# Loading eight groups' target places at once on VectorE, and two turning PSUM banks for spilled edges in two layers of a graph network

### What does this kernel compute?

```python
def _rgcn_layer(h, W, src, dst, rel, norm, activation):
    t = jnp.einsum('nd,rdo->rno', h, W)
    msg = t[rel, src] * norm
    agg = jax.ops.segment_sum(msg, dst, num_segments=N_NODES)   # 6250 nodes, 128 features
    ...
# L0: three such layers (relu, relu, none); then layer norm of x + result
# L1: one layer, msg = sigmoid(gate[src, rel] + gate_bias[rel]) * (x @ weight[rel])[src]
h = jax.ops.segment_sum(msg, dst, num_segments=n_nodes) + bias
...
x = _layernorm(x + _L0_gnn_ref(x, src, dst, edge_type_8, edge_weight1, ...), axis=-1)
x = _layernorm(x + _L1_gnn_ref(x, ..., src, dst, edge_type_5), axis=-1)
```

### What was edited?

The node numbers of eight groups are read into eight registers by one call at the head of every four steps, without the check at run time that they lie in range; every second spilled window takes its place from the same registers, the others are read singly, also without that check. In the first two layers the spilled edges are summed in bank 6 and bank 1 by turns, and TensorE waits for the add before last instead of the last one; the other layers go on with bank 6 alone. VectorE's wait for a batch's codes moves behind the first add of the batch, and TensorE waits at the start of the first layer until the preparation's use of bank 1 is over.

```diff
+        window_ps = [banks[:, 6, :], banks[:, 1, :]]
...
+        def window_of(layer, k):
+            return window_ps[k % 2 if layer < 2 else 0]
+
+        def window_free(layer, i, u):
+            first = isinstance(i, int) and i == 0
+            if layer >= 2:
+                return adds_before(layer, i, u) + (0 if first and u == 0 else 1)
+            if u >= 2:
+                return adds_before(layer, i, u - 2) + (0 if first and u == 2 else 1)
+            return 0 if first else adds_before(layer, i - 1, STEPS - 2) + 1
...
-            def add_spill(layer, i, k, count):
-                start = dve.value_load(base_row[0:1, bass.ds(i * BG + SUPER * k, 1)], min_val=0, max_val=N_NODES - 1)
+            def first_nodes(i, g, groups):
+                _, starts = nc.values_load_multi_w_load_instructions(
+                    base_row[0:1, bass.ds(i * BG + g, groups)], engines=[mybir.EngineType.DVE],
+                    min_val=0, max_val=N_NODES - 1,
+                    skip_runtime_bounds_check_because="it is a node number that the edges name as their target")
+                return starts
+
+            def add_spill(layer, i, k, count, start):
...
-                nc.vector.tensor_tensor(at, at, window[:, 0:SWIN], ALU.add).then_inc(added, 1)
+                nc.vector.tensor_tensor(at, at, window_of(layer, k)[:, 0:SWIN], ALU.add).then_inc(added, 1)
...
-            def add_group(layer, i, g, count):
-                start = dve.value_load(base_row[0:1, bass.ds(i * BG + g, 1)], min_val=0, max_val=N_NODES - 1)
+            def add_group(layer, i, g, count, start):
...
+                    start = starts[4] if u % 4 == 0 else first_nodes(i, SUPER * k, 1)[0]
+                    add_spill(layer, i, k, adds_before(layer, i, u), start)
...
+            def last_starts(i, u):
+                if u >= 4:
+                    return first_nodes(i, u // 4 * 8 - 8, 8)
+                return None if isinstance(i, int) and i == 0 else first_nodes(i - 1, 24, 8)
...
-                dve.wait_ge(codes_loaded[now], uses(layer, half, par) * 16 + 16)
                 for u in range(STEPS):
+                    if u % 4 == 0:
+                        starts = last_starts(i, u)
                     if u % 2 == 0:
-                        add_before(layer, i, u)
+                        add_before(layer, i, u, starts)
+                    if u == 0:
+                        dve.wait_ge(codes_loaded[now], uses(layer, half, par) * 16 + 16)
...
-                    wait(pe, added, adds_before(layer, i, u) + (0 if first else 1))
+                    wait(pe, added, window_free(layer, i, u))
...
-                    nc.tensor.matmul(window[:, 0:SWIN], gathered[:, a % RING, :], spill_hot[k % 2][:, q, :],
+                    nc.tensor.matmul(window_of(layer, k)[:, 0:SWIN], gathered[:, a % RING, :], spill_hot[k % 2][:, q, :],
...
+                if layer == 0:
+                    pe.wait_ge(spill_ready, BATCHES)
```

More of the change, by code:

```diff
@@ L1258, in add_spill @@
                 at = sums[:, bass.ds(start, SWIN)]
-                nc.vector.tensor_tensor(at, at, window[:, 0:SWIN], ALU.add).then_inc(added, 1)
-            def add_group(layer, i, g, count):
-                o = g // 8
-                start = dve.value_load(base_row[0:1, bass.ds(i * BG + g, 1)], min_val=0, max_val=N_NODES - 1)
+                nc.vector.tensor_tensor(at, at, window_of(layer, k)[:, 0:SWIN], ALU.add).then_inc(added, 1)
+            def add_group(layer, i, g, count, start):
                 if g % 8 == 0:
-                    dve.wait_ge(w_done, batch(layer, i) * 4 + (o + 1))
+                    dve.wait_ge(w_done, batch(layer, i) * 4 + (g // 8 + 1))
                 wait(dve, added, count)
@@ L1268, in add_group, with add_before @@
                 nc.vector.tensor_tensor(at, at, w_ps[:, g % 8 * WIN:(g % 8 + 1) * WIN], ALU.add).then_inc(added, 1)
-            def add_before(layer, i, u):
+            def add_before(layer, i, u, starts):
                 if u >= 2:
-                    add_spill(layer, i, u // 2 - 1, adds_before(layer, i, u))
+                    k = u // 2 - 1
+                    start = starts[4] if u % 4 == 0 else first_nodes(i, SUPER * k, 1)[0]
+                    add_spill(layer, i, k, adds_before(layer, i, u), start)
@@ L1274, in add_before, with add_groups @@
                 elif not (isinstance(i, int) and i == 0):
-                    add_spill(layer, i - 1, SB - 1, adds_before(layer, i, u))
-            def add_groups(layer, i, u):
+                    add_spill(layer, i - 1, SB - 1, adds_before(layer, i, u), starts[4])
+            def add_groups(layer, i, u, starts):
                 count = adds_before(layer, i, u) + (1 if u % 2 == 0 else 0)
-                for a in range(4 if u % 4 < 2 else 0):
+                for a in range(4 if u % 4 < 2 and starts else 0):
@@ L1281, in add_groups @@
                     if u >= 4:
-                        add_group(layer, i, u // 4 * 8 - 8 + u % 4 * 4 + a, count + a)
-                    elif not (isinstance(i, int) and i == 0):
-                        add_group(layer, i - 1, 24 + u * 4 + a, count + a)
+                        add_group(layer, i, u // 4 * 8 - 8 + u % 4 * 4 + a, count + a, starts[u % 4 * 4 + a])
+                    else:
+                        add_group(layer, i - 1, 24 + u * 4 + a, count + a, starts[u * 4 + a])
+            def last_starts(i, u):
+                if u >= 4:
+                    return first_nodes(i, u // 4 * 8 - 8, 8)
+                return None if isinstance(i, int) and i == 0 else first_nodes(i - 1, 24, 8)
@@ L1301, in body @@
                         find_spills(layer, i, now, u // 2 + 1)
-                    add_groups(layer, i, u)
+                    add_groups(layer, i, u, starts)
                     if final:
@@ L1330, in hybrid_layer @@
                 count = adds_before(layer, BATCHES, 0)
-                add_spill(layer, BATCHES - 1, SB - 1, count)
+                starts = first_nodes(BATCHES - 1, 24, 8)
+                add_spill(layer, BATCHES - 1, SB - 1, count, starts[4])
                 for g in range(24, BG):
-                    add_group(layer, BATCHES - 1, g, count + g - 23)
+                    add_group(layer, BATCHES - 1, g, count + g - 23, starts[g - 24])
                 for j in range(4):
@@ L1601, in sum_spills @@
                     pe.wait_ge(spill_hot_ready, batch(layer, i) * SB + (k + 1))
-                    first = isinstance(i, int) and i == 0 and u == 0
-                    wait(pe, added, adds_before(layer, i, u) + (0 if first else 1))
+                    wait(pe, added, window_free(layer, i, u))
                 for q in ((0, 1, 2), (3, 4))[u % 2]:
```

### What did one profiled run look like?

How to read it: one execution, slowest core, us unless ns; L and a number is a source line. 1 busy time by engine, 2 the same in 40 slices (tenths; PEclk the granted TensorE clock), 3 DMA queues, 4 the chain that set the end, 5 groups by cost and what they waited for, 6 DMA issues and landing times. The chain is left out here.

```text
span 6936.0 us, 128029 instructions
## 1 busy us (share of the span) xinstructions
PE 4916.9 (71%) x32615; PEld 4280.6 (62%) x32615; DVE 3184.7 (46%) x8619; ACT 2402.8 (35%) x7489; POOL 2720.1 (39%) x2761
## 2 busy tenths in 40 slices
PE   4655557877778777777787766666666677777776
PEld 2333347766767676766676666656666476666675
DVE  8999974333334343333343333333333344444444
ACT  1111123333334333333343344443444433333332
POOL 0000015544445454444453533333334254444443
PEclk7666678899899888888887877777777687777777
DMA  2111136656556565565665544444444355555554
GB/s 56 40 41 41 40 98 187 184 176 183 176 179 199 161 185 178 175 181 173 182 187 154 166 130 135 132 137 131 135 132 142 102 176 153 158 152 155 152 159 108
DMA packets 698864, 993.97 MB, mean 143 GB/s; under 512 B 137689, under 2 KB 463608, under 8 KB 698136
## 3 DMA queue, kind: packets, MB, share of 16 engines
q1 hardware_dynamic: 568056, 707.96, 31.6%
q0 software_dynamic: 87104, 178.43, 12.1%
q10 hardware_dynamic: 42976, 99.56, 4.3%
HBM read 596.92 MB, written 385.44 MB: 142 GB/s over the span
## 5 line engine op out<-in xcount | busy, mean ns | idle before, releaser
L675 POOL DMA_INDIRECT gathered<-table,rows_now x2720 | 2691.4, 989 | 3358.8 <-PE banks L1607 2208.1
L1584 PE MATMUL banks<-code_hot,tiles 128*128 128x128 f32 x8704 | 1524.7, 330 | 494.4 <-DVE code_hot L1214 252.2
L1584 PEld LDWEIGHTS banks<-code_hot,tiles 128*128 128x128 f32 x8704 | 1340.6, 235 | 523.5 <-issue 270.0
L1268 DVE TENSOR_TENSOR sums<-sums,banks 128x16 f32 x2176 | 373.5, 172 | 2023.2 <-DVE sums L1268 949.5
L1607 PE MATMUL banks<-spill_hot,gathered 128*128 128x64 f32 x5440 | 871.0, 298 | 590.0 <-DVE sums L1259 406.3
L900 ACT ACTIVATE g_out<-banks,scales 128x128 f32<-128x128 f32 x3264 | 930.7, 369 | 906.3 <-PE banks L1563 840.6
L1607 PEld LDWEIGHTS banks<-spill_hot,gathered 128*128 128x128 f32 x5440 | 823.6, 222 | 638.1 <-DVE sums L1259 433.9
L908 ACT ACTIVATE acc_sb<-banks 128x256 f32<-128x256 f32 x1088 | 422.0, 388 | 1209.2 <-PE banks L1584 1207.1
L1406 PE MATMUL banks<-wbuf,h_t 128*98 128x384 f32 (+2 forms) x1408 | 703.8, 590 | 61.7 <-ACT rows_out L801 26.7
L1214 DVE TENSOR_TENSOR code_hot<-iota,codes 128x512 f32<-128x512 f32 x1088 | 743.0, 683 | 5.2 <-issue 5.2
L1563 PE MATMUL banks<-h_odd,src_hot 98*128 98x128 f32 (+1 forms) x4352 | 728.9, 321 | 1.6 <-issue 1.0
(11 more groups left out here) (162 smaller groups left out, 3194.9 us busy)
## 6 DMA issues: line engine op xcount, KB each, us to landing
fetched_rows<-g_out SPq DMA_DIRECT2D x1088, 256.0 KB
tiles<-fetched_rows SPq DMA_DIRECT2D x1088, 256.0 KB
src_line<-cell_src SPq DMA_DIRECT2D x272, 392.0 KB
table<-rows_out ACTq DMA_DIRECT2D x192, 392.0 KB
gathered<-table,rows_now POOLq DMA_INDIRECT x2720, 3.4
table<-rows_out ACTq DMA_DIRECT2D x64, 245.0 KB
res<-in_x SPq DMA_DIRECT2D x126, 49.0 KB
h_odd<-hrow ACTq DMA_DIRECT2D x64, 49.0 KB
```

The source lines that it names most:

```text
L675: nc.gpsimd.indirect_dma_start(gathered[:, s, :], None, tables[layer % 2][0:NPAD * R0, :], bass.IndirectOffsetOnAxis(ap=rows_now[now][:, k ...
L1268: nc.vector.tensor_tensor(at, at, w_ps[:, g % 8 * WIN:(g % 8 + 1) * WIN], ALU.add).then_inc(added, 1)
L1584: last = nc.tensor.matmul(acc[:, at:at + CODES], tiles[:, u % TILES, a, :], code_hot[u % 2][:, a, :], start=(a % 2 == 0), stop=(a % 2 == 1))
```

### How long did it take before?

| | before |
|---|---|
| median of 3 runs | 6942.19 us (6941.6 to 6946.93) |
| the profiled execution, its own time | 6937.83 us |
| span of its profile | 6936.0 us |
| mean granted TensorE clock | 0.803 of full speed |
| TensorE matmul busy | 4916.9 us (71% of the span) |
| TensorE weight load busy | 4280.6 us (62%) |
| VectorE busy | 3184.7 us (46%) |
| ScalarE busy | 2402.8 us (35%) |
| GpSimd busy | 2720.1 us (39%) |

### What happened to the run time?

Faster: a run takes 18.6% less time than it did.

The changed kernel took 5647.9 us (median; 5640.05 to 5656.17) against 6941.9 us: a ratio of 0.814, 95% interval 0.812 to 0.816, 1294 us less. The forecast was 6400 us, in a range of 6180 to 6680.

A forecast was written before the change was run, and what follows sets the result against it. The prediction took TensorE as the engine the others follow, mostly waiting for VectorE, which its adds make late. About 490 us of waits and 50 us of clock gave 6942 - 540 = 6400 us, range 6180 to 6680.

The forecast's parts named there:

- VectorE's removed time: Group adds in every four steps: places held in registers take 4.4 us off VectorE, 272 x 4.4 = 1.2 ms in all.
- Only what TensorE waits for counts: Four layers: of VectorE's 1.2 ms less, only the part that TensorE stands waiting for shortens the kernel.
- three quarters of 658 us: TensorE's waits for VectorE before spilled matmuls (406.3 us) and tile sums (252.2 us): about 490 us of them go.
- The clock, 50 us: TensorE's matmuls: standing still less often, TensorE holds its clock better (mean 0.803 before), some 50 us less.
- The second bank: Spilled sums in two layers: takes the add off TensorE's way even where VectorE is late; no size of its own.
- The strongest other side: Load of eight ahead of `code_hot` costs some 5 us, 1 us reaching TensorE per four steps: 7210 us; slower, chance 0.04.

### Why the forecast had the way right and the size wrong

**The main cause.** The gain is the time between VectorE's adds. One add followed the next after 0.93 us, of which it worked 0.17; the rest was reading the place (0.31 us), checking it (0.19 us of register work and a 0.02 us assertion) and the short register steps around them. After the change it is 0.30 us. With the eight reads in registers and only one bank the kernel took 5637.5 us, all of the gain of 1294 us; with the second bank and the old reads it took 6908.3 us, 0.45% under before. With two banks and each place read singly ahead of its add, but without the check, the adds stood 0.64 us apart and the time was 6174.6 us. The records of one read before, by line of the helper (op, times, ns at least/median/most):

```profile
L1263 DVEq FUSED_REGOPS  x3352: 57/190/190, 1036.7 to 6919.8; - x198
L1263 DVEq TENSOR_LOAD <-base_row x2176: 296/307/1855, 1036.3 to 6919.4; - x198
L1263 DVEq SEQ_ASSERT  x2176: 23/23/23, 1036.9 to 6920.0; - x198
```

**VectorE's removed time: right.** The forecast took 4.4 us off VectorE in every four steps, from an estimated 0.25 us for one add and 1 us for a read of eight, 272 x 4.4 = 1.2 ms in all. The traces give 0.30 us and 0.60 us: 8 x (0.93 - 0.30) - 0.60 = 4.4 us. That the sum came out so well is luck: eight adds were put 0.4 us too short and the read of eight 0.4 us too long. The kernel gained 1294 us, 4.8 us per four steps; layers 1, 2 and 4, each 68 times four steps, gained 5.3 to 5.7 us for each. Beyond the 4.4 us of the group adds, the spilled adds' reads became cheaper too: every second one comes with the eight, and the rest lost the check.

**"Only what TensorE waits for counts", three quarters of 658 us: the step that failed.** From VectorE's 1.2 ms the forecast went to the waits of TensorE that carried VectorE's name on two lines, for an add before the spilled matmuls (406.3 us) and for `code_hot` before the tile sums (252.2 us). It took three quarters of these, about 490 us, for all the idle time that a shorter VectorE could give back, and added 50 us for the clock: 540 us less. The runs gave 1294. In their place stood 826 us of idle time and 463 us of faster matmuls. Those two waits did shrink by 429 us (406.3 to 87.1 and 252.2 to 142.3), near the 490 forecast. But in the four layers TensorE's idle time fell by 826 us (1549 to 723, stretch less matmul busy time). Waits on the same two lines that the profile puts down to "issue" fell by 257 us (241.4 + 175.8 to 146.3 + 14.0), and the wait for the layer norm's `hrow`, which VectorE makes behind its adds, by 149 us (206.3 to 57.7). TensorE's lines, before and then after:

```profile
L1584 PE MATMUL banks<-code_hot,tiles 128*128 128x128 f32 x8704 | 1524.7, 330 | 494.4 <-DVE code_hot L1214 252.2 <-issue 241.4 <-DMA tiles<-fetched_rows 0.8
L1607 PE MATMUL banks<-spill_hot,gathered 128*128 128x64 f32 x5440 | 871.0, 298 | 590.0 <-DVE sums L1259 406.3 <-issue 175.8 <-DMA gathered<-table,rows_now 7.8
L1435 PE MATMUL banks<-ident,hrow 98*128 98x98 f32 x64 | 27.3, 426 | 206.3 <-DVE hrow L1191 206.3
L1615 PE MATMUL banks<-code_hot,tiles 128*128 128x128 f32 x8704 | 1340.5, 302 | 303.5 <-issue 146.3 <-DVE code_hot L1228 142.3 <-DMA tiles<-fetched_rows 14.0
L1637 PE MATMUL banks<-spill_hot,gathered 128*128 128x64 f32 x5440 | 791.8, 278 | 128.1 <-DVE sums L1280 87.1 <-DMA gathered<-table,rows_now 26.2 <-issue 14.0
L1466 PE MATMUL banks<-ident,hrow 98*128 98x98 f32 x64 | 27.1, 424 | 57.7 <-DVE hrow L1205 57.7
```

The share that a page's line names is one releaser's; the rest of its idle time has to be looked up.

**The clock, 50 us: the term that was mis-sized most.** The forecast gave 50 us to TensorE holding its clock better, without a calculation. The matmuls' busy time in the four layers fell by 463 us (4332 to 3869) with the same matmuls. 826 + 463 = 1289 us, the gain of the four layers. Against the forecast that is 336 us more of waits and 413 us more of clock. Layers 3 and 4 tell the two terms apart without a further run, by lengths and busy times of their stretches. Both lost about 167 us of idle time (589 to 422 and 366 to 200). In layer 3 the mean granted clock stayed, 0.75 to 0.76, and so did the busy time, 1189.6 to 1190.6 us: the layer gained 166 us. In layer 4 the clock rose from 0.79 to 0.95, the busy time fell by 196 us, and the layer gained 363 us. Why the clock of layer 3 did not rise was not tried; TensorE still stands idle there for 422 of 1613 us, in layer 4 for 200 of 1004. How a wait can cost clock shows in TensorE's timeline before (the second and the last line are eight matmuls of one kind, with a wait between them):

```profile
3005.19 2.05 PE L1594 MATMUL banks<-acc_sb,wbuf 128*128 128x128 f32 x16 [1.53 <-issue]
3007.07 1.06 PE L1563 MATMUL banks<-h_odd,src_hot 98*128 98x128 f32 x8
...
3011.60 0.45 PE L1430 MATMUL banks<-ident,h_t 128*98 128x128 f32 x1 [1.91 <-ACT h_t L760]
3011.84 2.04 PE L1563 MATMUL banks<-h_odd,src_hot 98*128 98x128 f32 x8
```

After standing still for 1.91 us, here for ScalarE, TensorE runs the same eight matmuls in 2.04 us instead of 1.06: the granted clock was 1.00 in the second line's stretch and 0.50 in the last's, its levels of 2.4 and 1.2 GHz. Not every wait did that: the one of 1.53 us ahead of the first line left the clock at 1.00. The Trainium skill, "TensorE: Matmul & The Clock Gate", section "HAM oscillation — how this bites in real kernels", tells of a kernel whose waits for a DMA between short stretches of matmuls throw the clock back each time. The trace of before agrees in kind, with 0.50 behind the wait above and 1.00 ahead of it, though here the wait is for another engine and not every one does it.

**The second bank was to take the add off TensorE's way in two layers, even where VectorE is late: it moved the wait.** With the bank alone and the reads as before TensorE's idle time fell by 400 us before the spilled matmuls and rose by 389 us before the tile sums, which need the `code_hot` that VectorE makes right behind that add. With one bank and the registers, layers 1 and 2 took 980 and 992 us, with two 979 and 996.

**Why the removed time came off.** VectorE and TensorE were each idle a part of the time, and neither looks full on the page (46% and 71% busy). But the eight group adds stood in two steps of every four, and there VectorE was the longer one; two one-hot buffers let neither engine run further ahead. By the starts of `code_hot` in the trace of the first layer VectorE took 13.7 us (mean, waits included) for the two steps with the adds and 5.6 us for the other two, while TensorE's matmuls of all four steps come to 1055.1 / 68 = 15.5 us. After the change the two steps with the adds took 8.3 us and the others 5.5: what the layer gained (5.5 us per four steps) went from the steps with the adds. Single unchecked reads put back ahead of the adds cost 2.4 and 2.3 us per four steps in layers 1 and 2, which is what they add to VectorE's order by an estimate from the traces, 8 x (0.64 - 0.30) - 0.60 for the read of eight that goes + 0.31 for a spilled place = 2.4 us; the time was 6174.6 us. Four checked reads put into the other two steps cost nothing: 5642.9 us. So for these amounts the place of the time decides, not VectorE's total.

**Where it did not come off.** In layer 3 TensorE's waits for `code_hot` are the same, while VectorE's wait for the load of the residual rows grew (before, then after; us, times, longest):

```profile
PE banks L1584 <- DVE code_hot L1214: 130.6, 31, 5.3
DVE y L1177 <- DMA res<-in_x: 205.8, 59, 6.1
PE banks L1615 <- DVE code_hot L1228: 130.4, 31, 5.5
DVE y L1191 <- DMA res<-in_x: 351.2, 59, 7.9
```

So more than half of the 252.2 us that the forecast counted for `code_hot` stood in the one layer where none of it went. Of the two steps with the adds the first kept its length there, 10.7 us from `code_hot` to `code_hot` in both traces, and the second fell from 6.7 to 4.0. VectorE came earlier to a load that was not there yet. That this load holds `code_hot` up was not tried.

**The strongest other side, a read of eight that costs as much as eight reads and holds up `code_hot` (7210 us): it did not happen.** A read of eight registers took 0.60 us, against 0.31 us for one.

### What carries over to other kernels?

A register read between two instructions of an engine can cost that engine its length though the page counts it as idle, so compare the starts of repeated short instructions with their durations, and read many places at once and in advance. When two engines are coupled by small buffers, compare their work over each stretch that the buffers span. Here time taken from the longer one came off nearly in full where nothing else held it, reads put elsewhere cost nothing, and one more buffer for one wait only moved it, as the next wait stood behind the same instruction. Count the clock as a term of its own where TensorE stands still often: here the faster matmuls were 463 of 1289 us.

### What did the runs show of the hardware?

- A read of one register from SBUF took VectorE's queue 0.31 us (median), a read of eight 0.60 us. The Trainium skill, "DMA: Bandwidth & Descriptors", section "Latency and other measured facts", gives a floor of some 600 ns for this instruction; the single reads of this trace are at half of that, so the measurement decides.
- The check of a read cost about as much as the read: repeated adds stood 0.93 us apart with read and check, 0.64 us with the read alone, and 0.30 us with the places read in advance.
- Reads placed where VectorE would have waited, 1072 of them with their checks, changed the time by nothing that shows (5642.9 against 5647.9 us).
- Single unchecked reads whose values nothing uses were not in the programs that ran (549 reads in the trace, as without them); the 1072 unused reads with a check were.
